# An eight-stage transformer kernel: attention in head groups, mask rows fetched by index, an 8-bit feed-forward in finer steps, and units of shared work moved

## The edit

In stage 2 the norm is cut into two halves and the wait for the small constants comes behind it; the gather of the tokens comes before the transposes of `pick`, whose copies go to ScalarE; row numbers are gathered with the tokens, and two indirect DMAs fetch just the chosen rows of the mask, which are transposed and picked by 16 matmuls; attention runs in eight groups of four heads, with banks and probability tiles per group, the negated maximum as the bias of Exp, and the sum taken by Exp itself; the kept part of the rows is added while the second projection runs, and the rest is added two tiles at a time. In stage 4 the rounding becomes one VectorE pass in fp32, one ScalarE pass (Relu with a bias, to bf16) and one VectorE pass in bf16; copies of transposed data go to ScalarE; two of the six products of each batch go to GpSimd, after a ScalarE copy; the last part runs in eight steps of 256 tokens with GpSimd adding the rows. In stage 6 two of the eight shared units run behind the expert blocks. In stage 7 the parts of the three norms are interleaved and placed at other units, and the last low part of the hidden values comes after the first unit of attention.

```diff
--- before.py
+++ after.py
...
@@ -578,28 +584,51 @@
...
-            sp.dma_start(mask[:].rearrange("p b j s -> p (b j) s"),
-                         dram["attention_mask"].rearrange("b (j p) s -> p (b j) s", p=P)).then_inc(mask_in, 16)
...
+            nc.gpsimd.iota(number[:], [[P, B * TT]], base=0, channel_multiplier=1, allow_small_or_imprecise_dtypes=True)
             pool_s.done(nc.gpsimd.memset(k[:], 0.0), "consts")
-            norm.pool(pool, 0)
+            pool_s.wait(pool, "consts")
+            for norm in norms:
+                norm.pool(pool, 0)
+            pool.wait_ge(row_no_ready, 1)
+            for t in range(T2):
+                nc.gpsimd.indirect_dma_start(
+                    mask_rows[:, t, :], None, dram["attention_mask"].rearrange("b q s -> (b q) s"),
+                    bass.IndirectOffsetOnAxis(ap=row_no[:, t:t + 1], axis=0)).then_inc(mask_in, 16)
...
+            for b, bank in enumerate((0, 1, 4, 5)):
+                pe_s.wait(act, f"pickT{b}")
+                act_s.done(A.activation(pickT[:, b * TT:(b + 1) * TT, :], ps[:, bank, :].rearrange("p (j s) -> p j s", j=TT),
+                                        ACT.Copy), f"pickT{b}")
...
             for t in range(T2):
-                ve_s.wait(act, f"biased{t}")
-                act_s.done(nc.scalar.activation(prob[:], prob[:], ACT.Exp), f"exp{t}")
+                pe_s.wait(act, f"mask{t}")
+                act_s.done(A.activation(mask_turned[:, t, :], ps[:, t, :], ACT.Copy), f"mask{t}")
+            pe_s.wait(act, "v")
+            act_s.done(A.activation(v[:], ps[:, 5, :].rearrange("p (t d) -> p t d", t=T2), ACT.Copy), "v")
...
+            for n in range(GROUPS):
+                ve_s.wait(act, f"minus{n}")
+                for g in range(HG):
+                    last = A.activation(prob[:, n, g, :], prob[:, n, g, :], ACT.Exp, bias=minus_mx[:, n, g:g + 1],
+                                        accum_out=total[:, n, g:g + 1])
+                act_s.done(last, f"exp{n}")
...
-            for b in range(B):
-                for j in range(TT):
-                    last = nc.tensor.transpose(ps[:, 2 + b, j * P:(j + 1) * P], pick[:, b * TT + j, :], ident[:])
-                pe_s.done(last, f"pickT{b}")
...
-            pe.wait_ge(mask_in, 16)
-            for b in range(B):
-                pe.wait_ge(half_free, b + 1)
-                for kt in range(TT):
-                    for j in range(TT):
-                        last = nc.tensor.matmul(ps[:, 0, kt * P:(kt + 1) * P], mask[:, b, j, kt * P:(kt + 1) * P],
-                                                pick[:, b * TT + j, :], start=(j == 0), stop=(j == TT - 1))
-                last.then_inc(half_full, 1)
-            pe.wait_ge(half_free, B + 1)
-            for t in range(T2):
-                for n in range(2 * TT):
-                    last = nc.tensor.matmul(ps[:, 1, t * P:(t + 1) * P], half_mask[:, t * 2 * TT + n, :],
-                                            pick[:, t * 2 * TT + n, :], start=(n == 0), stop=(n == 2 * TT - 1))
-            pe_s.done(last, "bias")
+            for b, bank in enumerate((0, 1, 4, 5)):
+                for j in range(TT):
+                    last = nc.tensor.transpose(ps[:, bank, j * P:(j + 1) * P], pick[:, b * TT + j, :], ident[:])
+                pe_s.done(last, f"pickT{b}")
...
+            pe.wait_ge(mask_in, 32)
+            for t in range(T2):
+                for j in range(TT):
+                    last = nc.tensor.transpose(ps[:, t, j * P:(j + 1) * P], mask_rows[:, t, j * P:(j + 1) * P], ident[:])
+                pe_s.done(last, f"mask{t}")
+            for t in range(T2):
+                act_s.wait(pe, f"mask{t}")
+                for n in range(2 * TT):
+                    last = nc.tensor.matmul(ps[:, 2, t * P:(t + 1) * P], mask_turned[:, t, n % TT * P:(n % TT + 1) * P],
+                                            pick[:, t * 2 * TT + n, :], start=(n == 0), stop=(n == 2 * TT - 1))
+            pe_s.done(last, "bias")
...
+            def scores(n):
...
+            for n in range(4):
+                scores(n)
+            for n in range(GROUPS):
+                act_s.wait(pe, f"exp{n}")
+                if n >= 2:
+                    ve_s.wait(pe, f"probT{n - 2}")
+                for g in range(HG):
+                    last = nc.tensor.transpose(ps[:, n % 2, g * P:(g + 1) * P], prob[:, n, g, :], ident[:])
+                pe_s.done(last, f"probT{n}")
+                if n + 4 < GROUPS:
+                    scores(n + 4)
+                if n:
+                    weigh(n - 1)
+            weigh(GROUPS - 1)
...
-            for t in range(B * TT):
-                if t >= 4:
-                    ve_s.wait(pe, f"row{t - 4}")
-                pe_s.done(nc.tensor.matmul(ps[:, t % 4, 0:D], pickT[:, t, :], y[:, t // (2 * TT), :], start=True, stop=True),
-                          f"scatter{t}")
+            for n in range(B * TT // 2):
+                if n >= 4:
+                    ve_s.wait(pe, f"row{n - 4}")
+                for i in range(2):
+                    last = nc.tensor.matmul(ps[:, n % 4, i * D:(i + 1) * D], pickT[:, n * 2 + i, :], y[:, n // TT, :],
+                                            start=True, stop=True)
+                pe_s.done(last, f"scatter{n}")
...
+            halves = [norm.parts(dve, 0, lambda j, i=i: core.x[:, i * 2 * TT + j, :], lambda j, i=i: xa[:, i * 2 * TT + j, 0:D],
+                                 xn_ready) for i, norm in enumerate(norms)]
+            for part in range(2):
+                for half in halves:
+                    half[part]()
             dve.wait_ge(small_in, 16 * 7)
-            norm.vector(dve, 0, lambda j: core.x[:, j, :], lambda j: xa[:, j, 0:D], xn_ready)
...
+            for b in range(B):
...
-            for b in range(B):
-                pe_s.wait(dve, f"pickT{b}")
-                ve_s.done(V.tensor_copy(pickT[:, b * TT:(b + 1) * TT, :], ps[:, 2 + b, :]), f"pickT{b}")
...
-            with dve.Fori(0, B) as b:
-                dve.wait_ge(half_full, b + 1)
-                V.tensor_copy(half_mask[:, bass.ds(b * TT, TT), :], ps[:, 0, :].rearrange("p (k s) -> p k s", s=P)
-                              ).then_inc(half_free, 1)
...
-                                      bar[:].unsqueeze(1).to_broadcast([P, T2, P]), ALU.add), "bias")
+            ve_s.wait(dve, "xs")
+            V.tensor_copy(row_no[:], xs[:, :, D + 2]).then_inc(row_no_ready, 1)
...
-                pe_s.wait(dve, f"scores{t}")
-                for r in range(4):
-                    last = V.scalar_tensor_tensor(out=prob[:, r * 4:r * 4 + 4, :],
-                                                  in0=ps[:, 2 + r, :].rearrange("p (g s) -> p g s", g=HG), scalar=HD ** -0.5,
-                                                  in1=bias[:, t, :].unsqueeze(1).to_broadcast([P, HG, P]),
-                                                  op0=ALU.mult, op1=ALU.add)
-                link(last)
-                link(V.tensor_reduce(mx[:], prob[:], AX, ALU.max))
-                ve_s.done(V.tensor_tensor(prob[:], prob[:], mx[:].unsqueeze(2).to_broadcast([P, H, P]), ALU.subtract),
-                          f"biased{t}")
-                act_s.wait(dve, f"exp{t}")
-                link(V.tensor_reduce(total[:], prob[:], AX, ALU.add))
-                link(V.reciprocal(inv[:], total[:]))
-                for r in range(4):
-                    pe_s.wait(dve, f"probT{t}{r}")
-                    ve_s.done(V.tensor_copy(probT[:, r * 4:r * 4 + 4, :], ps[:, 2 + r, :].rearrange("p (g s) -> p g s", g=4)),
-                              f"probT{t}{r}")
-                pe_s.wait(dve, f"av{t}")
-
-                ve_s.done(V.tensor_tensor(o[:, t, :].rearrange("p (g r d) -> p g r d", g=HG, r=HG),
-                                          ps[:, 6, 0:D].rearrange("p (g r d) -> p g r d", g=HG, r=HG),
-                                          inv[:].rearrange("p (r g) -> p g r", r=HG).unsqueeze(3).to_broadcast([P, HG, HG, HD]),
-                                          ALU.mult), f"o{t}")
...
+            def biased(n):
...
+                link(V.scalar_tensor_tensor(out=prob[:, n, :, :], in0=ps[:, 2 + r, :].rearrange("p (g s) -> p g s", g=HG),
+                                            scalar=HD ** -0.5, in1=bias[:, t, :].unsqueeze(1).to_broadcast([P, HG, P]),
+                                            op0=ALU.mult, op1=ALU.add))
+                link(V.tensor_reduce(mx[:, n, :], prob[:, n, :, :], AX, ALU.max))
+                ve_s.done(V.tensor_scalar(minus_mx[:, n, :], mx[:, n, :], -1.0, None, ALU.mult), f"minus{n}")
+
+            for n in range(3):
+                biased(n)
+            for n in range(GROUPS):
+                pe_s.wait(dve, f"probT{n}")
+                ve_s.done(V.tensor_copy(probT[:, n, :, :], ps[:, n % 2, :].rearrange("p (g s) -> p g s", g=HG)), f"probT{n}")
+                if n + 3 < GROUPS:
+                    biased(n + 3)
+                if n % 4 == 3:
```

(257 more changed lines are left out.)

377 lines of the change are left out of this document (196 added, 181 removed).

## What the kernel has to compute

```python
x = x + _L0_xattn_ref(_layernorm(x, axis=-1), ctx_1024, ctx_1024, ...)        # stage 1
x = x + _L0_ffn_ref(_layernorm(x, axis=-1), L0_ffn_attention_mask, ...)       # stage 2
x = x + _L1_xattn_ref(_layernorm(x, axis=-1), ctx_1024, ctx_1024)             # stage 3
x = x + _L1_ffn_ref(_layernorm(x, axis=-1), ...)                              # stage 4
x = x + _L2_xattn_ref(_layernorm(x, axis=-1), ctx_1024, ctx_1024, ...)        # stage 5
x = x + _L2_ffn_ref(_layernorm(x, axis=-1), ...)                              # stage 6
x = x + _L3_xattn_ref(_layernorm(x, axis=-1), ctx_1024, mask_BxSxS2_ff0, ...) # stage 7
x = x + _L3_ffn_ref(_layernorm(x, axis=-1), ...)                              # stage 8
...
def _L0_ffn_ref(x, attention_mask, position_ids, router_w, router_b, wq, wk, wv, wo, w1, w2, ln1, ln2):
    weights = (x @ router_w)[..., 0] + router_b[0]
    topv, topi = jax.lax.top_k(weights, k)
    sel_idx = jnp.sort(topi[:, :kc], axis=1)
    x_sel = x[bidx, sel_idx]
    m_sel = m[bidx[:, :, None], sel_idx[:, :, None], sel_idx[:, None, :]]
...
    sc = jnp.einsum('bhqd,bhkd->bhqk', q, kk) / np.sqrt(hd).astype(np.float32)
    sc = sc + m_sel[:, None]
    a = jax.nn.softmax(sc, axis=-1)
    o = jnp.einsum('bhqk,bhkd->bhqd', a, v).transpose(0, 2, 1, 3).reshape(b, kc, d) @ wo
    x1 = x_sel + o
    x2 = x1 + jax.nn.gelu(rmsnorm(x1, ln2) @ w1) @ w2
    out = jnp.zeros_like(x).at[bidx, sel_idx].set(x2 * w_sel[..., None])
    return out + x * (1.0 - sel_mask)[..., None]

def _L1_ffn_ref(x, clip_x, clip_down, w_gate, w_up, w_down):
    def _act_fake_quant(x, clip_factor):
        scale = jax.nn.sigmoid(clip_factor) * jnp.max(jnp.abs(x)) / QMAX
        return jnp.clip(_ste_round(x / scale), -QMAX - 1.0, QMAX) * scale
    def _weight_fake_quant(w):
        scale = jnp.max(jnp.abs(w), axis=1, keepdims=True) / QMAX
        return jnp.clip(_ste_round(w / scale), -QMAX - 1.0, QMAX) * scale
    xq = _act_fake_quant(x, clip_x[0])
    gate = jnp.einsum('bsh,ih->bsi', xq, _weight_fake_quant(w_gate))
    up = jnp.einsum('bsh,ih->bsi', xq, _weight_fake_quant(w_up))
    h = _act_fake_quant(jax.nn.silu(gate) * up, clip_down[0])
    return jnp.einsum('bsi,hi->bsh', h, _weight_fake_quant(w_down))
```

## Where the time went without the edit

| | |
|---|---|
| median of 3 runs | 2071.16 us (2067.47 to 2071.69) |
| profiled execution, its own time | 2068.06 us |
| its span | 2066.2 us |
| TensorE matmul busy | 1639.6 us (79%) |
| VectorE busy | 1083.0 us (52%) |
| ScalarE busy | 805.6 us (39%) |
| GpSimd busy | 497.5 us (24%) |
| granted TensorE clock, mean | 0.882 |
| stage 2, from VectorE's first instruction to that of stage 3 | 225.5 to 424.8 us |
| stage 4, likewise | 491.6 to 648.8 us |
| tail of stage 6 and start of stage 7 | 991.7 to 1020.5 us |

### One profiled run, no edit

The page is one execution under the profiler, slowest core; times in us unless marked ns, Lnnn a source line. Parts: engine busy times, 40 slices in busy tenths (PEclk is TensorE's granted clock), DMA queues, the critical chain, the costliest instruction groups (busy, mean ns, idle before and its releaser), DMA issues. The chain is left out here.

```text
span 2066.2 us, 31033 instructions
## 1 busy us (share of the span) xinstructions
PE 1639.6 (79%) x10778; PEld 1090.6 (53%) x10782; DVE 1083.0 (52%) x2782; ACT 805.6 (39%) x1666; POOL 497.5 (24%) x534
## 2 busy tenths in 40 slices
PE   6999355764443997799279998998999984899994
PEld 2233155543112656577235665664674664788884
DVE  6442445366775524533467547637636636444443
ACT  3767100122120211123157737736737720455552
POOL 2000100000001300624232701810831533333321
PEclk8999676687675997999689999999999995999998
DMA  3000400021004210258621400410320212577785
GB/s 117 1 1 1 145 0 0 1 82 43 0 0 154 105 36 23 92 153 250 206 88 34 152 21 12 142 53 1 131 86 12 99 47 102 175 229 237 229 235 174
DMA packets 92879, 189.56 MB, mean 92 GB/s; under 512 B 10544, under 2 KB 56496, under 8 KB 92408
## 3 DMA queue, kind: packets, MB, share of 16 engines
q1 hardware_dynamic: 75384, 130.05, 19.5%
q0 software_dynamic: 17376, 57.98, 8.4%
HBM read 149.68 MB, written 44.40 MB: 94 GB/s over the span
## 5 line engine op out<-in xcount | busy, mean ns | idle before, releaser
L3235 ACT ACTIVATE l3x_prob<-l3x_biased,l3x_neg_max 128x512 f32<-128x512 f32 x256 | 183.7, 721 | 46.1 <-DVE l3x_neg_max L3328 45.9
L3328 DVE CUSTOM_DVE_ANT_0 l3x_biased<-ps,l3x_mask 128x512 f32<-128x512 f32 x256 | 172.9, 679 | 13.7 <-PE ps L3109 7.0
L2690 PE MATMUL ps<-l3f_x_hi,l3f_w 128*128 128x256 f16 x1012 | 171.2, 274 | 3.8 <-DVE l3f_x_lo L2817 2.4
L402 ACT ACTIVATE l0x_prob<-ps 128x1024 f32<-128x1024 f32 x128 | 122.5, 1028 | 79.9 <-PE ps L347 79.9
L3119 PE MATMUL ps<-ident,l3x_prob 128*128 128x128 f32 x1024 | 143.2, 284 | 0.0
L2690 PE MATMUL ps<-l3f_x_lo,l3f_w 128*128 128x256 f16 x506 | 138.6, 274 | 0.0
L3244 ACT ACTIVATE l3x_probT<-ps 128x512 f32<-128x512 f32 x192 | 112.2, 587 | 47.6 <-PE ps L3119 47.6
L3135 PE MATMUL ps<-l3x_probT,l3x_v 128*64 128x256 f32 x1024 | 124.6, 385 | 5.0 <-ACT l3x_probT L3244 5.0
L3119 PEld LDWEIGHTS ps<-ident,l3x_prob 128*128 128x128 f32 x1024 | 112.2, 143 | 26.9 <-issue 21.3
L2806 DVE TENSOR_TENSOR l3f_h<-l3f_silu,ps 128x256 f32<-128x256 f32 x115 | 48.3, 421 | 140.6 <-ACT l3f_silu L2755 140.6
L2690 PEld LDWEIGHTS ps<-l3f_x_hi,l3f_w 128*128 128x128 f16 x1012 | 99.5, 98 | 18.6 <-issue 4.3
(11 more groups left out here) (604 smaller groups left out, 3602.8 us busy)
## 6 DMA issues: line engine op xcount, KB each, us to landing
l3f_w<-l3f_parts SPq DMA_DIRECT2D x23, 1408.0 KB, 6.6
l3f_w<-l3f_parts SPq DMA_DIRECT2D x23, 768.0 KB, 6.4
l3x_raw<-in_l3f_weights POOLq DMA_DIRECT2D x32, 544.0 KB, 4.0
l3f_parts<-l3x_raw_parts POOLq DMA_DIRECT2D x32, 544.0 KB, 3.2
l2f_w<-in_l2f_w SPq DMA_DIRECT2D x46, 256.0 KB, 3.2
xs_rows<-in_blank_rows SPq DMA_DIRECT2D x1, 5934.0 KB, 25.3
l2f_xs<-xs_rows SPq DMA_DIRECT2D x23, 258.0 KB, 3.4
l0f_mask<-in_attention_mask SPq DMA_DIRECT2D x1, 4096.0 KB, 20.6
```

The lines of the kernel that those rows point to most:

```text
L402: nc.scalar.activation(prob[:, n % KEPT, 2 * h:2 * h + 2, :], ps[:, bank:bank + 2, :], ACT.Sigmoid, scale=0.25).then_inc(prob_ready, 1)
L2690: last = nc.tensor.matmul(ps[:, f % RING, g * N:(g + 1) * N], w13[:, i, part, c * 2 * F + at:c * 2 * F + at + P], x[:, i, c, :], start=(n ...
L3235: nc.scalar.activation(prob[:, unit % 4, :], biased[:, unit % 4, :], ACT.Exp, scale=-1.0, bias=neg_max[:, u // 4, u % 4:u % 4 + 1], accum_ ...
L3328: V.tensor_tensor_reduce(out=biased[:, unit % 4, :], in0=ps[:, u % 3, :], in1=mask[:, u % 8 // 2, :], scale=-1.0, scalar=3.0e38, op0=ALU.a ...
```

## Timing with the edit

The edit saved 5.7% of the run time.

The changed kernel took 1950.38 us in the median of four runs (1948.34 to 1952.32), against 2069.64 us for the kernel before on the same chip: a ratio of 0.9432, with a 95% interval of 0.9419 to 0.9444. The profiled execution has a span of 1949.2 us, against 2066.2.

What follows compares the result with a forecast made beforehand. Stages 2 and 4 were taken as chains of waits, not one busy engine. Stage 2 -52, stage 4 -57, stage 6 -7, stage 7 -6 sum to -122; nine tenths, -110, gives 1961 us, between 1938 and 1990.

Steps and rivals of the forecast that it cites:

- attention: Stage 2's attention: eight groups let alternating engines overlap and steady work may raise TensorE's clock; 28 us from 53, -25.
- the middle of stage 4: Stage 4's products, VectorE busy 36.4 of 45 us: move to about 34 us, set by ScalarE, -10.
- the preparation: Stage 4's preparation, VectorE busy 31 of 41 us: two passes and all copies go to idle ScalarE, -21.
- the last part of stage 4: Stage 4's end, 56 us with engines strictly alternating: becomes a pipeline of about 27 us, -26.
- the mask: Stage 2: 80 mask matmuls, 21 us, become 8 transposes and 16 matmuls; gather moves ahead of the `pick` transposes; -19.
- stage 2's start and tail: Start loses the 4.79 us constants wait and part of a 3.1 us GpSimd wait, -7; tail's adds lose half, -6.
- stage 7: Stage 7 saves 3 us at its start and 3 us over its batches: -6.
- a colder TensorE: Stage 2: TensorE, less warmed by mask work, gives back 5 us.
- Stage 6: Two shared units fewer before the blocks gain about 9 us; behind them they fill a 15.35 us wait, costing 2: -7.

## Looking back

### Why the prediction was right, and where its terms missed

**The direction and the size.** The forecast was 1961 us, from a sum of -122 us cut to -110; the kernel went from 2069.64 to 1950.38 us, by 119.3. The sum of the terms was nearer than the cut value. That the sum came so near is in part luck: attention and the middle of stage 4 gave 13.6 us less than forecast, the preparation and the last part of stage 4 another 4, while the mask, stage 2's start and tail, stage 7 and the untouched stages 3 and 5 gave about 14 us more.

**The main cause.** In the changed code stage 2 became 50.4 us and stage 4 46.5 us shorter; put alone into the kernel before, the new stage 2 gave 47.4 us and the new stage 4 55.0 us (with stage 5's gain behind it), 102.4 of the 119.3. The largest single part, 42.4 us, comes from engines that took turns and now work at the same time, in attention (-18.0) and in the last part of stage 4 (-24.4). The rest of the two stages is work or waits that went: the mask's matmuls (-16.9 for their stretch), work of stage 4's preparation given to an idle ScalarE (-18.6), waits and halved adds at the start and tail of stage 2 (-15.7). Of these parts only the 42.4 us were tried by runs of their own; the others are read from the traces.

**Without overlap the finer steps lose.** With every operation of the changed kernel kept and only the look-ahead taken away, attention took 73.4 us instead of 35.0 (53.0 before the change), and the last part of stage 4 took 59.6 us instead of 29.2 (53.5 before). So finer steps gained here only where the next step's front is issued ahead of this step's end. What the cheaper operations alone would give in the old, coarse steps was not run. In attention it could be up to 9 us of the 18.0, an estimate from the two passes per tile that went, in the timeline of VectorE before the change:

```profile
336.27 2.29 DVE L865 TENSOR_TENSOR l0f_prob<-l0f_prob,l0f_mx 128x2048 f32<-128x2048 f32 x1
...
340.54 2.29 DVE L868 TENSOR_REDUCE l0f_total<-l0f_prob 128x16 f32<-128x2048 f32 x1 [1.98 <-ACT l0f_prob L602]
```

**The mask.** Predicted was that 80 matmuls and 21 us would become 8 transposes and 16 matmuls, with the gather placed earlier, for 19 us, less 5 for a colder TensorE. The trace has 1.04 us of transposes and 3.84 us of matmuls, and the stretch up to the copy of kT lost 16.9 us, 2.9 more than the net forecast. The gather alone gained only 1 us by coming first (10.4 to 9.4 us from the one-hot matrices to the gathered rows): it now starts on the low clock itself, with 0.75 over its window, where before the transposes of `pick` stood ahead of it at 0.53 and the gather ran at 1.00. The 5 us for a colder TensorE were put too high: behind the gather the transposes of the norm took 1.11 us instead of 0.66 and the projections of q and k 3.78 and 2.32 us instead of 3.52 and 1.89, 1.1 us together. GpSimd's queue gave back a little: the norm's power waited behind two indirect DMA issues, and VectorE waited 2.91 us for it instead of 0.81.

**Attention: the step that failed.** The prediction had TensorE's 30.5 us shrink since steady work would raise its clock, and put attention at 28 us, -25. It took 35.0 us, -18, because the same 160 instructions of TensorE did not shrink: they took 32.6 us. TensorE did become steady, busy 23.56 of the last 24 us. But the granted clock fell from 1.00 to 0.50, 1.2 GHz, in the first 3 us of attention, while TensorE was busy with the first scores after a wait of 1.59 us, and stayed there. Page "TensorE: Matmul & The Clock Gate" of the Trainium skill, Part 1, puts it as "activity releases the throttle"; here the trace disagrees for attention, with a busy share of 98% at 1.2 GHz, and the measurement decides; it agrees for the last part of stage 4, where the look-ahead took the clock from 0.50 to 0.82 and the same 96 matmuls from 24.6 to 16.0 us. Widening the weighting matmuls from 16 to 40 columns on average changed neither the clock (0.50) nor the time (35.0 us); what held the clock down stays open.

**The middle of stage 4: mis-sized.** Predicted was a part of 34 us set by ScalarE, -10; measured were 40.7 us, -3.4. The rows point to VectorE's queue and the three pairs of PSUM banks that TensorE, ScalarE and VectorE hand round. Timelines of VectorE, TensorE and ScalarE in the changed kernel:

```profile
504.99 3.34 DVE L1480 TENSOR_REDUCE l1f_hmax<-l1f_hT 128x1 f32<-128x3072 f32 x1
508.25 1.39 DVE L1473 SCALAR_TENSOR_TENSOR l1f_hT<-ps,l1f_up_scale,l1f_silu 128x512 f32<-128x512 f32 x2
```

```profile
509.14 0.59 PE L1382 MATMUL ps<-l1f_xqT,l1f_gateT 128*128 128x512 bf16 x2 [1.94 <-DVE l1f_hT L1473]
```

```profile
510.20 0.69 ACT L1312 ACTIVATE l1f_silu<-ps,l1f_gate_scale 128x512 f32<-128x512 f32 x1 [2.12 <-PE ps L1382]
```

The maximum of the batch before stands in VectorE's queue for 3.34 us ahead of two products. The banks of these products come free only behind it, so TensorE waits 1.94 us for VectorE, and ScalarE waits 2.12 us for TensorE. With all products on VectorE and ScalarE's eight copies gone, this part took 43.9 us, so less work for ScalarE did not shorten it; as TensorE's clock was lower too in that run (0.82 instead of 0.90), it does not measure VectorE's share. A run with the maxima elsewhere, which would show their share by itself, was not made.

**The last part of stage 4** was put at -26 and gave -24.4, although VectorE and GpSimd slow each other. VectorE's bf16 pass takes 0.56 us without the look-ahead, and 0.97 us in the median with it; the fp32 pass goes from 1.01 to 1.48 us:

```profile
L1490 DVE TENSOR_SCALAR l1f_hq<-l1f_hq x8: 559/968/1100, 527.5 to 545.1; 128x1536 bf16<-128x1536 bf16 x8
```

(durations: least, median, most, in ns.) Before GpSimd's first addition at 531.5 us these passes take 0.56 and 1.01 us also in the changed kernel, with ScalarE at work beside them, so ScalarE is not the reason. It can be GpSimd that pays: without the look-ahead an fp32 pass that starts at 537.32 us keeps its 1.01 us, and the addition that starts 0.17 us behind it takes 1.43 us instead of 0.72:

```profile
537.49 1.43 POOL L1264 TENSOR_TENSOR x_sb<-x_sb,l1f_part 128x256 f32<-128x256 f32 x1 [0.78 <-DVE l1f_part L1496]
```

Page "GPSIMD Engine Reference" of the Trainium skill, section 8, says that GpSimd shares its SBUF interfaces with VectorE and contends with VectorE's instructions in a two-port mode or with two SBUF inputs; the trace agrees that the two contend, by 0.4 to 0.5 us per pass of VectorE, and does not show which of the two conditions it was.

**The preparation of stage 4** was put at -21, since VectorE hands two passes and all copies to ScalarE, and gave -18.6: VectorE's busy time in it fell from 46.2 to 33.8 us and its idle time from 13.3 to 7.1. The start and tail of stage 2 were put at -7 and -6 and gave -8.9 and -6.8: the wait of 4.79 us for constants went, and so did the wait of 3.1 us for GpSimd, and the adds run two tiles at a time.

**Stage 6** was put at -7, from 9 us of blocks that could start earlier and 2 us lost behind them; it gave -6.7. The blocks started 10.0 us earlier after the last send, as forecast, but only 0.4 us were lost behind them. The other 2.9 us were lost where the prediction had nothing: 1.3 up to the last send and 1.6 in the blocks. That the total agrees is luck in this point.

**Stage 7** was put at -6 and gave -9.0. This rests on the traces alone: no run isolated it. It took 674.0 to 675.0 us in the three profiled kernels with the old code, and 663.5 to 667.1 us in the five with the new.

**What was missed altogether** is the untouched stage 5, 4.3 us shorter between the two traces, and 4 to 7 us shorter with the new stage 4 in every profiled kernel: GpSimd's first instruction there came 10.9 us after the first DMA issue in the old kernel, and 3.7 us after it with stage 4 changed alone, and VectorE's wait for GpSimd in that place fell from 12.62 to 5.43 us. That GpSimd had been idle for 63.6 us in the one and had just added rows in the other is what differs in the rows; that this is the reason was not tried.

### What to carry to other kernels

When a stage is a chain of hand-overs, work out the period of a step twice: as the sum of its parts, and as the busiest engine's share; look-ahead moves the time from the first towards the second, and in both places tried here splitting without it made the time worse than before the split. Then take the busiest engine at its present clock unless a row shows that the same instructions ran faster. In every in-order queue, look for the one long operation that stands between short ones others wait for: the busy share does not show what it costs, and here a part forecast from the busiest engine at 34 us took 40.7.

### What the hardware showed that was not expected

- TensorE held a granted clock of 0.50 (1.2 GHz) through 24 us in which it was busy for 23.56, with transposes, score matmuls of 32 rows and weighting matmuls of 16 columns in turn.
- Four fp32 weighting matmuls (eight instructions) of 64 columns took 1.97 us, four of 16 columns 1.89 us, at that clock; the loading of weights was busy for about 22 of 24 us with either.
- VectorE's passes from SBUF to SBUF took 1.48 us instead of 1.01 (fp32) and 0.97 us instead of 0.56 (bf16) beside GpSimd's additions. Where such an fp32 pass started 0.17 us before an addition, the pass kept its 1.01 us, and the addition took 1.43 us instead of 0.72.
- GpSimd began its first instruction of stage 5 10 to 11 us after the stage's first DMA issue in the two kernels where it had been idle for 63 us, and 3.7 to 4.9 us after it in the six where it had worked until just before.
